# An attention and ternary FFN kernel on eight cores: the value projection of four heads at once, and a new order of the odd heads' tail

## The chip, the cores and the metric

One Trainium2 chip; the program runs on 8 cores at once, each doing its own share without exchanging data. The time is the device time of the slowest core in microseconds (us), from single executions. TensorE is called PE here, its weight loads PEld, VectorE DVE, ScalarE ACT, GpSimd POOL and SyncE (which starts the DMAs) SP.

## The reference

The input x has 2 sequences of 1024 tokens by 512. There are 16 heads of 128, and the hidden layer of the FFN has 1365 rows. `ternary_quant` sets every weight to -s, 0 or s, with s the mean absolute value of the matrix.

```python
def attention(x, W_Q, W_K, W_V, W_O):
    q = einsum('bsd,hed->bhse', x, W_Q); k = ...; v = ...
    scores = where(causal, -1e9, q @ k.T / sqrt(128))
    z = softmax(scores) @ v
    return einsum('bhse,hde->bsd', z, W_O)
def ffn(x, w1, w3, w2):
    g = silu(x @ ternary_quant(w1).T) * (x @ ternary_quant(w3).T)
    return g @ ternary_quant(w2).T
x = x + layernorm(attention(layernorm(x)))
x = x + layernorm(ffn(layernorm(x)))
```

## The kernel before, in words

Each sequence is shared by 4 cores; a core owns 256 of its queries (every fourth token) and computes keys and values of all 1024 tokens. Everything is in the 4-byte float format that PE takes; a factor that must be exact is held as a high part and a low part, and a product is then three matmuls (`TERMS`: high by high, high by low, low by high). ACT writes the high part of a PSUM result and DVE subtracts it to get the low one, so each PE result passes through ACT and then DVE, and frees its PSUM bank when DVE is done.

The work of a head h is a list of named steps, written by hand for each engine: `steps(h)` for PE, `vector_steps(h)` for DVE, `scalar_steps(h)` for ACT (L82 to L140). Semaphores join them. The steps are:

- S (`scores`, L1121): scores of the two query tiles, 9 matmuls of 512 columns. DVE takes the maxima (L914 to L922), ACT the exponentials (L714), and DVE packs them (step P, L926).
- K and Q (`keys` L1079, `queries` L1090): keys of head h+1 in two halves, each 12 matmuls of 512 columns, and queries, 12 of 256.
- T (`transpose_probs`, L1141): the three blocks of weights are transposed. T 0 waits for ACT's exponentials, T 1 for P.
- V (`values`, L1102): values of the first 512 keys only, for a pair of heads. Step ("V", pair, part) is two key tiles of 128 by 256 columns (two heads by 128), 24 matmuls of 256 columns: stationary is a tile of the tokens, moving are the value weights w_v. Part 0 is done in an even head, part 1 in the next odd one, there in two pieces ("half V" and "V").
- Z (`weigh_values`, L1158): weights by values for these keys, 8 matmuls of 512 down to 160 columns.
- Y (`weigh_tokens`, L1183): for the other 512 keys, in odd heads and for both heads of the pair together, the tokens themselves are weighed, in four chunks c of 128 features. ACT and DVE split each (DVE L870 and L872, `split_sums`).
- W (`project_weighed`, L1221): the weighed tokens times w_v are added onto the Z sums of each head, in the bank accum2 for the even head and score1 for the odd one; 4 chunks, each one matmul of 256 and one of 128 columns. ACT (L724) and DVE (L870, L872) then split the sum.
- O (`output`, L1233): that result times the output weights, 3 matmuls of 512 columns; the first two need ACT's high part, the third DVE's low part. DVE adds it into `acc` (L983).

PSUM has eight banks: score0 to 2, tp0 and tp1, accum0 to 2. `RING` (L163) lists the steps that take accum0 and accum1 in turn; `take_turn` waits until the step two places back is evacuated. T uses tp0, tp1 and score0, Y tp0 and tp1.

Between its steps DVE also prepares the ternary weights: the sums of absolute values (L849, 33 of them, heads 1 to 6 without 4) and the cuts (L859 and L861, 22 of them in heads 8 to 13). `ABS_COUNT` and `CUT_COUNT` say how many fall to a head, `ROOM` behind which step of an even or odd head (sums, cuts). POOL makes the low parts of the weights; the two buffers of w_v hold one pair each.

In head 13 the two W come before the last V; the four O of heads 12 and 13 are done in head 15, two ahead of its scores and two behind. After head 15 come the layernorm, the FFN's two products and the last layernorm.

Of the kernel before, what the change touches and what calls it, by code (L numbers as in the profile page):

```python
# [67 lines left out]
ABS_COUNT = {1: 6, 2: 8, 3: 8, 5: 5, 6: 6}  # L68
# [5 lines left out]
CUT_COUNT = {8: 4, 9: 4, 10: 4, 11: 3, 12: 4, 13: 3}  # L74


def in_turn(h, values, weighed):
# [4 lines left out]
def steps(h):  # L82
# [10 lines left out]
    if h == HEADS - 2:  # L93
        return [*s, ("K", h + 1, 0), t[0], ("K", h + 1, 1), t[1], t[2], ("Q", h + 1, 0)]
    pair = h // 2
    if h % 2 == 0:
        return ahead + [("Z", h, 0), ("V", pair + 1, 0)]
    mean = [("M", 0, 0)] if h == MEANS else []
    y = [("Y", pair, c) for c in range(C)]
    return ahead + [y[0], y[1], *mean, ("Z", h, 0), y[2], y[3], ("half V", pair + 1, 1), ("W", h - 1, 0),  # L100
                    *in_turn(h, ("V", pair + 1, 1), ("W", h, 0))] + ([("O", n, t) for n in (h - 1, h) for t in range(QT)] if h < LAST - 2 else [])


def vector_steps(h):
# [43 lines left out]
def is_use(op):  # L148
# [1285 lines left out]
```

## Time and profile before

| what | value |
|---|---|
| median of 3 runs | 359.74 us (359.37 to 360.33) |
| the profiled execution | 359.8 us |
| its span, slowest core (core 6) | 357.9 us (the cores: 356.8 to 357.9) |
| granted PE clock of that core | 0.996 of full speed |
| PE busy | 347.4 us (97% of the span), 2126 matmuls |
| PEld busy | 309.1 us (86%) |
| DVE busy | 263.3 us (74%) |
| ACT busy | 158.2 us (44%) |
| POOL busy | 93.6 us (26%) |

The 1.9 us between the span and the execution's time lie around the first and the last instruction. Matmuls are pipelined, so the duration of one says little; the distance from the start of a group to the start of the next is what it takes. All rows are of core 6. In the timeline a row is the start in us from the span's start, the duration of the group, the engine, line, operation, output and input, shapes and count.

### The profile page before, as it was taken

Reading aid. Unit: us, or ns where it says so; the run is one execution under the profiler, and the core shown is the slowest. Engines: PE = TensorE matmul, PEld = TensorE weight load, DVE = VectorE, ACT = ScalarE, POOL = GpSimd, SP = SyncE. Lnnn points to the kernel's source line nnn. Section 1 sums busy time; section 2 is a strip of 40 time slices with the busy share of each in tenths; the row PEclk is TensorE's granted clock in tenths of the full one; section 3 lists DMA queues with packets and bytes.
Section 4 is the critical chain, followed back from the end, with each engine's and each line's share of the span. In section 5 each row is a group of like instructions: output and inputs, shape, how many; then the busy total and the mean of one; then the engine's idle time right before and its main releaser. Section 6 shows DMA issues by size and latency. Waiting matters only on the chain.

```text
span 357.9 us, 5533 instructions; the slowest of 8 cores (356.8 to 357.9 us)
## 1 busy us (share of the span) xinstructions
PE 347.4 (97%) x2126; PEld 309.1 (86%) x2126; DVE 263.3 (74%) x563; ACT 158.2 (44%) x333; POOL 93.6 (26%) x83
## 2 busy tenths in 40 slices
PE   6899999999999999999999999999999999999993
PEld 6888989898989898889988998889898989978882
DVE  4974495879774766856697779776977758878983
ACT  1484672446236533644363635363437245333320
POOL 3362841241224032304222403240243101211000
PEclk9999999999999999999999999999999999999998
DMA  6997385120394120212022201211031200920001
GB/s 172 330 275 200 92 264 148 59 76 14 90 302 113 57 88 7 82 60 89 2 68 79 55 34 60 88 31 59 1 90 38 52 0 13 280 65 0 0 2 59
DMA packets 9098, 32.14 MB, mean 90 GB/s; under 512 B 1136, under 2 KB 1264, under 8 KB 8304
## 3 DMA queue, kind: packets, MB, share of 16 engines
q1 hardware_dynamic: 9072, 31.79, 29.8%
q8 instruction: 17, 0.28, 0.3%
q14 instruction: 9, 0.07, 0.1%
HBM read 31.26 MB, written 0.52 MB: 89 GB/s over the span
## 4 chain that ended last, share of the span: by engine, by line
PE 92%; DVE 3%; DMA 2%; POOL 1%; issue 1%; ACT 0%; SPq 0%; POOLq 0%; DVEq 0%
PE score L1085 12%; PE accum L1085 12%; PE accum L1115 12%; PE score L1137 9%; PE accum L1097 6%; PE tp L1202 6%; PE score L1340 4%; PE tp L1155 4%; PE accum L1250 3%; PE tp L1250 3%; PE accum L1366 3%; PE tp L1204 3%; PE accum L1177 2%; PE score L1177 2%; DMA ternary_f<-x 2%; PE accum L1228 2%
## 5 line engine op out<-in xcount | busy, mean ns | idle before, releaser
L577 POOL TENSOR_TENSOR w_kqo<-raw_kqo,w_kqo 128x512 fp32r<-128x512 f32 x16 | 20.7, 1295 | 129.7 <-ACT w_kqo L654 129.7
L714 ACT ACTIVATE probs<-score,small 128x512 f32<-128x512 f32 x48 | 32.8, 686 | 48.3 <-DVE small L914 33.1
L1115 PE MATMUL accum<-w_v,tokens 128*128 128x256 f32 x384 | 50.7, 286 | 0.0
L1085 PE MATMUL score<-tokens,w_kqo 128*128 128x512 f32 x192 | 47.9, 398 | 0.0
L1115 PEld LDWEIGHTS accum<-w_v,tokens 128*128 128x128 f32 x384 | 47.3, 191 | 0.2 <-issue 0.2
L1085 PE MATMUL accum<-tokens,w_kqo 128*128 128x512 f32 x192 | 46.4, 390 | 0.0
L1085 PEld LDWEIGHTS accum<-tokens,w_kqo 128*128 128x128 f32 x192 | 36.0, 188 | 7.7 <-DVE w_kqo L795 0.2
L1085 PEld LDWEIGHTS score<-tokens,w_kqo 128*128 128x128 f32 x192 | 34.9, 188 | 6.7
L567 POOL TENSOR_TENSOR w_kqo<-raw_kqo,w_kqo 128x1024 fp32r<-128x1024 f32 x14 | 33.6, 2400 | 13.9 <-ACT w_kqo L650 13.9
L1137 PE MATMUL score<-keys,qt 128*128 128x512 f32 x144 | 35.8, 391 | 0.1
L587 POOL TENSOR_TENSOR w_v<-raw_v,w_v 128x1024 fp32r<-128x1024 f32 x7 | 16.8, 2406 | 61.3 <-ACT w_v L661 61.3
L1202 PE MATMUL tp<-by_rows 128*128 128x512 f32 (+1 forms) x116 | 31.8, 339 | 0.0
L1137 PEld LDWEIGHTS score<-keys,qt 128*128 128x128 f32 x144 | 26.5, 188 | 5.6 <-DVE keys L810 0.5
L1097 PE MATMUL accum<-tokens,w_kqo 128*128 128x256 f32 x192 | 26.7, 288 | 0.0
L1204 PE MATMUL tp<-by_rows 128*128 128x256 f32 (+1 forms) x116 | 26.7, 249 | 0.0
L810 DVE TENSOR_TENSOR keys<-score,keys 128x512 fp32r<-128x512 f32 x16 | 11.1, 692 | 20.6 <-ACT keys L666 20.6
L932 DVE TENSOR_TENSOR by_rows<-tp,by_rows 128x512 fp32r<-128x512 f32 x32 | 22.0, 688 | 5.2 <-ACT by_rows L720 5.2
L1097 PEld LDWEIGHTS accum<-tokens,w_kqo 128*128 128x128 f32 x192 | 23.8, 189 | 0.4 <-issue 0.4
L810 DVE TENSOR_TENSOR values<-accum,values 128x512 fp32r<-128x512 f32 x16 | 11.0, 690 | 17.3 <-ACT values L666 17.3
L729 ACT ACTIVATE y_rows<-tp 128x256 fp32r<-128x256 f32 x29 | 11.2, 385 | 27.8 <-PE tp L1204 27.8
L1202 PEld LDWEIGHTS tp<-by_rows 128*128 128x128 f32 x116 | 21.8, 188 | 1.5
L666 ACT ACTIVATE values<-accum 128x512 fp32r<-128x512 f32 x16 | 9.5, 602 | 29.9 <-PE accum L1115 29.9
(165 smaller groups left out, 719.0 us busy)
## 6 DMA issues: line engine op xcount, KB each, us to landing
raw_kqo<-wkqo SPq DMA_DIRECT2D x14, 512.0 KB, 3.6
ternary_f<-w SPq DMA_DIRECT2D x2, 2816.0 KB, 11.5
raw_kqo<-wkqo SPq DMA_DIRECT2D x18, 256.0 KB, 2.7
raw_v<-wv SPq DMA_DIRECT2D x7, 512.0 KB, 3.6
ternary_f<-x SPq DMA_DIRECT2D x8, 256.0 KB, 7.1
ternary_f<-w SPq DMA_DIRECT2D x1, 1536.0 KB, 11.2
tokens_f<-w SPq DMA_DIRECT2D x1, 1536.0 KB, 8.7
ternary_f<-w SPq DMA_DIRECT2D x1, 1280.0 KB, 8.3
```

The lines of the kernel that those rows point to most:

```text
L567: nc.gpsimd.tensor_tensor(w_kqo[:, n % 2, 1, 0:2 * D], raw_kq(n), f32(w_kqo[:, n % 2, 0, 0:2 * D]), ALU.subtract).then_inc(s_kq, 1)
L577: nc.gpsimd.tensor_tensor(w_kqo[:, n % 2, 1, 2 * D:3 * D], raw_kqo[:, 2 * D:3 * D], f32(w_kqo[:, n % 2, 0, 2 * D:3 * D]), ALU.subtract).th ...
L714: nc.scalar.activation(probs[:, PLACES[n]:PLACES[n] + HALF], score[n][:, :], ACT.Exp, bias=negmax[:, t:t + 1], scale=1.0 if n == 1 else -1 ...
L810: nc.vector.tensor_tensor(lo, src, f32(hi), ALU.subtract).then_inc(s_acc_free, 1)
L932: nc.vector.tensor_tensor(lo, t_bank(op[2]), f32(hi), ALU.subtract).then_inc(s_t_free, 1)
L1085: ins = nc.tensor.matmul(bank(op)[:, :], w_kqo[:, head % 2, a, c * E:(c + 1) * E], xnt[:, b, c, half_of(half)], start=(c == 0 and n == 0), ...
L1097: ins = nc.tensor.matmul(dst, w_kqo[:, head % 2, a, D + c * E:D + (c + 1) * E], own[:, b, c, :, 0:OWN], start=(c == 0 and n == 0), stop=(c ...
L1115: ins = nc.tensor.matmul(bank(op)[:, k * 2 * E:(k + 1) * 2 * E], xnt[:, a, c, q_tile(2 * part + k)], w_v[:, pair % 2, b, c * 2 * E:(c + 1) ...
L1137: ins = nc.tensor.matmul(score[tile + half][:, :], qt[:, a, q_tile(tile)], kt[:, b, half_of(half)], start=(n == 0), stop=(n == 2))
L1202: nc.tensor.matmul(sums[:, :, first:P], x_rows[:, 0, j, q_tile(c)], p[:, :, q], start=(j == 0), stop=False)
L1204: ins = nc.tensor.matmul(sums[:, 0:2, first:P], x_rows[:, 1, j, q_tile(c)], p[:, 0:2, q], start=False, stop=(j == HK - 1))
L1250: ins = nc.tensor.matmul(bank(op)[:, :], zt[:, h % 2, a, z_tile(t)], w_kqo[:, (h + 1) % 2, b, 2 * D:3 * D], start=(n == 0), stop=(n == 2))
```

## The change

From head 4 on, V is done for four heads at once. In heads 4, 8 and 12 stand four V steps, ("V", pair, QUAD + j), one for each key tile j, each 12 matmuls of 512 columns (four heads by 128) with the w_v of both pairs as moving operand; they lie between T 2 and the second K. The other heads from 2 on have no V. The values of heads 0 to 3 are made as before. `v_low` now holds four heads.

In odd heads from 3 on the order of PE is Y 0 to Y 3, Z, and then W chunk by chunk with a wait for each chunk: chunks 0, 1, 2 of the even head, chunk 0 of the odd one, chunk 3 of the even one, chunks 1, 2, 3 of the odd one. Y 2 gets the bank score0, and Y 3 takes tp0 as soon as Y 0 is evacuated. The O steps of a pair of heads' two tiles are interleaved: both tiles' first two matmuls, then the third of each. In head 13 no V is left behind W; O (12, 0) moves from head 15 to head 14, between its two S steps. DVE's sums and cuts get other places and counts: 4 sums behind T 2 in heads 1 and 3, and in head 8 and 12 cuts behind each V.

```diff
-ABS_COUNT = {1: 6, 2: 8, 3: 8, 5: 5, 6: 6}
+ABS_COUNT = {1: 8, 2: 6, 3: 8, 5: 5, 6: 6}
-CUT_COUNT = {8: 4, 9: 4, 10: 4, 11: 3, 12: 4, 13: 3}
+QUAD = 2
+CUT_COUNT = {8: 8, 9: 1, 10: 2, 11: 1, 12: 8, 13: 2}
+def values_in(h):
+    if h < 2:
+        return [("V", 1, h)]
+    return [("V", h // 2, QUAD + j) for j in range(HK)] if h % 4 == 0 else []
+def outputs(h):
+    return [("O", n, t) for n in (h - 1, h) for t in range(QT)] if h < LAST - 2 else []
...
     if h == HEADS - 2:
-        return [*s, ("K", h + 1, 0), t[0], ("K", h + 1, 1), t[1], t[2], ("Q", h + 1, 0)]
+        return [s[0], ("O", h - 2, 0), s[1], ("K", h + 1, 0), t[0], ("K", h + 1, 1), t[1], t[2], ("Q", h + 1, 0)]
...
     if h % 2 == 0:
-        return ahead + [("Z", h, 0), ("V", pair + 1, 0)]
+        return ahead[:-1] + values_in(h) + [ahead[-1], ("Z", h, 0)]
...
-    return ahead + [y[0], y[1], *mean, ("Z", h, 0), y[2], y[3], ("half V", pair + 1, 1), ("W", h - 1, 0),
-                    *in_turn(h, ("V", pair + 1, 1), ("W", h, 0))] + ([("O", n, t) for n in (h - 1, h) for t in range(QT)] if h < LAST - 2 else [])
+    return ahead + mean + [*y, ("Z", h, 0), ("W", h - 1, 0), ("W", h, 0)] + outputs(h)
...
-ROOM = ({("S", 2): (4, 2), ("K", 1): (4, 2)},
-        {("S", 2): (4, 2), ("T", 2): (2, 0), ("Y", 3): (2, 1), ("W", 0): (0, 1)})
+ODD = {("S", 2): (4, 1), ("T", 2): (4, 1)}
+ROOM = ({("S", 2): (0, 1), ("V", QUAD): (0, 2), ("V", QUAD + 1): (0, 2), ("V", QUAD + 2): (0, 2), ("V", QUAD + 3): (0, 1)},
+        ODD, {("S", 2): (4, 1), ("K", 1): (2, 1)}, ODD)
...
+                if part >= QUAD:
+                    for c in range(C):
+                        for n, (a, b) in enumerate(TERMS):
+                            ins = nc.tensor.matmul(bank(op).rearrange("p (l e) -> p l e", l=2),
+                                                   xnt[:, a, c, q_tile(part - QUAD)],
+                                                   w_v[:, :, b, c * 2 * E:(c + 1) * 2 * E], start=(c == 0 and n == 0),
+                                                   stop=(c == C - 1 and n == 2))
+                    ins.then_inc(s_acc, 1)
+                    return
...
-                elif pair < PAIRS - 1 and c >= 2:
-                    pe.wait_ge(s_y_free, C * pair + c - 1)
+                elif pair < PAIRS - 1 and c == C - 1:
+                    pe.wait_ge(s_y_free, C * pair + 1)
...
+            def project_weighed(pair, order):
+                for lane, c in order:
+                    pe.wait_ge(s_y_free, C * pair + c + 1)
...
+            def output_pair(h):
+                output(("O", h, 0), range(0, 2))
+                output(("O", h, 1), range(0, 2))
+                output(("O", h, 0), range(2, 3))
+                output(("O", h, 1), range(2, 3))
...
+                        project_weighed(h // 2, [(0, 0), (0, 1), (0, 2), (1, 0), (0, 3), (1, 1), (1, 2), (1, 3)])
```

How PE's instructions stand in an odd head, here head 3, from the V piece ahead of W on (L1115 is V, L1228 and L1229 are W; accum2 is the even head's bank, score1 the odd one's; rows with the same text follow each other where the chunks do). Before:

```order
L1115 MATMUL accum1<-w_v,tokens 128x256 [waits s_acc_free,s_v]
L1115 MATMUL accum1<-w_v,tokens 128x256 x11
L1228 MATMUL accum2<-y_rows,w_v 128x2x128 [waits s_y_free]
L1229 MATMUL accum2<-y_rows,w_v 128x128
L1228 MATMUL accum2<-y_rows,w_v 128x2x128
L1229 MATMUL accum2<-y_rows,w_v 128x128
L1228 MATMUL accum2<-y_rows,w_v 128x2x128
L1229 MATMUL accum2<-y_rows,w_v 128x128
L1228 MATMUL accum2<-y_rows,w_v 128x2x128
L1229 MATMUL accum2<-y_rows,w_v 128x128
L1115 MATMUL accum1<-w_v,tokens 128x256 x12
L1228 MATMUL score1<-y_rows,w_v 128x2x128 [waits s_y_free]
```

And now the same W, which follows the last matmul of Z (L1249 and L1250 are W):

```order
L1249 MATMUL accum2<-y_rows,w_v 128x2x128 [waits s_y_free]
L1250 MATMUL accum2<-y_rows,w_v 128x128
L1249 MATMUL accum2<-y_rows,w_v 128x2x128 [waits s_y_free]
L1250 MATMUL accum2<-y_rows,w_v 128x128
L1249 MATMUL accum2<-y_rows,w_v 128x2x128 [waits s_y_free]
L1250 MATMUL accum2<-y_rows,w_v 128x128
L1249 MATMUL score1<-y_rows,w_v 128x2x128 [waits s_y_free]
L1250 MATMUL score1<-y_rows,w_v 128x128
L1249 MATMUL accum2<-y_rows,w_v 128x2x128 [waits s_y_free]
L1250 MATMUL accum2<-y_rows,w_v 128x128
L1249 MATMUL score1<-y_rows,w_v 128x2x128 [waits s_y_free]
L1250 MATMUL score1<-y_rows,w_v 128x128
```

The two V pieces are gone, and the eight pieces of W are in one run, each with a wait.

PE at the end of head 13 and in head 14, before (L1115 is the last V, L1137 the scores):

```order
L1115 MATMUL accum0<-w_v,tokens 128x256 x12
L1137 MATMUL score0<-keys,qt 128x512 [waits s_t_free,s_acc_free]
L1137 MATMUL score0<-keys,qt 128x512 x2
L1137 MATMUL score1<-keys,qt 128x512 [waits s_acc_free]
L1137 MATMUL score1<-keys,qt 128x512 x2
L1137 MATMUL score2<-keys,qt 128x512 [waits s_acc_free]
L1137 MATMUL score2<-keys,qt 128x512 x2
```

And now, behind the last W (L1171 is the scores, L1280 O (12, 0)):

```order
L1171 MATMUL score0<-keys,qt 128x512 [waits s_t_free,s_acc_free]
L1171 MATMUL score0<-keys,qt 128x512 x2
L1280 MATMUL tp0<-w_kqo,zt 128x512 [waits s_o,s_z_hi]
L1280 MATMUL tp0<-w_kqo,zt 128x512
L1280 MATMUL tp0<-w_kqo,zt 128x512 [waits s_acc_free]
L1171 MATMUL score1<-keys,qt 128x512 [waits s_acc_free]
L1171 MATMUL score1<-keys,qt 128x512 x2
L1171 MATMUL score2<-keys,qt 128x512 [waits s_acc_free]
L1171 MATMUL score2<-keys,qt 128x512 x2
```

The V has gone from between W and the scores, and O (12, 0) stands between the first S and the second.

## Rows read from the trace of the kernel before

**Rows 1.** The page: the chain that ended last, its shares of the span by engine.

```profile
PE 92%; DVE 3%; DMA 2%; POOL 1%; issue 1%; ACT 0%; SPq 0%; POOLq 0%; DVEq 0%
```

**Rows 2.** The page: the value matmuls (busy us, mean ns of one | idle before).

```profile
L1115 PE MATMUL accum<-w_v,tokens 128*128 128x256 f32 x384 | 50.7, 286 | 0.0
```

**Rows 3.** Timeline (start us, duration), PE: keys, transposes, values, scores around head 4.

```profile
105.37 2.88 PE L1085 MATMUL accum<-tokens,w_kqo 128*128 128x512 f32 x12
108.09 0.63 PE L1155 MATMUL tp<-identity,probs 128*128 128x128 f32 x4
...
114.47 3.06 PE L1115 MATMUL accum<-w_v,tokens 128*128 128x256 f32 x24
117.37 2.23 PE L1137 MATMUL score<-keys,qt 128*128 128x512 f32 x9
```

**Rows 4.** Timeline, PE, tail of head 5: tokens, Z, tokens, values, outputs.

```profile
127.32 0.39 PE L1202 MATMUL tp<-by_rows 128*128 128x512 f32 x1
...
129.41 0.48 PE L1177 MATMUL score<-by_rows,values 128*128 128x512 f32 x1
...
130.66 0.43 PE L1202 MATMUL tp<-by_rows 128*128 128x512 f32 x1
...
132.79 1.68 PE L1115 MATMUL accum<-w_v,tokens 128*128 128x256 f32 x12
...
137.68 1.60 PE L1250 MATMUL tp<-w_kqo,zt 128*128 128x512 f32 x6
```

**Rows 5.** Timeline, head 3: first tokens (PE); sums, keys, first token split (DVE).

```profile
90.16 0.39 PE L1202 MATMUL tp<-by_rows 128*128 128x512 f32 x1
...
89.52 1.26 DVE L849 TENSOR_REDUCE small<-ternary_f 128x1 f32<-128x512 f32 x2
...
90.99 0.69 DVE L810 TENSOR_TENSOR keys<-score,keys 128x512 fp32r<-128x512 f32 x1 [0.21 <-ACT keys L666]
...
91.78 0.42 DVE L870 TENSOR_TENSOR rest<-tp,y_rows 128x256 f32<-128x256 f32 x1
92.24 0.42 DVE L872 TENSOR_TENSOR y_rows<-tp,rest 128x256 fp32r<-128x256 f32 x1
```

**Rows 6.** Timeline, PE, queries and transposes: head 4, then head 8; DVE's cuts and packing, head 8.

```profile
108.47 1.69 PE L1097 MATMUL accum<-tokens,w_kqo 128*128 128x256 f32 x12
110.00 0.60 PE L1155 MATMUL tp<-identity,probs 128*128 128x128 f32 x4
...
183.12 1.66 PE L1097 MATMUL accum<-tokens,w_kqo 128*128 128x256 f32 x12
184.72 0.63 PE L1155 MATMUL tp<-identity,probs 128*128 128x128 f32 x4
...
181.64 0.48 DVE L859 TENSOR_SCALAR is_less<-ternary_f,small 128x512 f32<-128x512 f32 x1
...
184.01 0.55 DVE L926 TENSOR_TENSOR probs<-probs 128x384 f32<-128x384 f32 x1
```

**Rows 7.** Timeline, heads 13 and 14: projections, values, scores (PE); splits (ACT, DVE).

```profile
283.54 0.38 PE L1228 MATMUL accum<-y_rows,w_v 128*128 128x256 f32 x1
...
285.44 1.65 PE L1115 MATMUL accum<-w_v,tokens 128*128 128x256 f32 x12
286.92 2.23 PE L1137 MATMUL score<-keys,qt 128*128 128x512 f32 x9
...
284.71 0.39 ACT L724 ACTIVATE zt<-accum 128x256 fp32r<-128x256 f32 x1 [2.14 <-PE accum L1229]
...
286.51 0.42 DVE L872 TENSOR_TENSOR zt<-score,rest 128x256 fp32r<-128x256 f32 x1
```

**Rows 8.** Timeline, heads 14 and 15: outputs, scores (PE); split of the queries (DVE).

```profile
296.92 0.86 PE L1250 MATMUL tp<-w_kqo,zt 128*128 128x512 f32 x3
...
298.30 2.00 PE L1137 MATMUL score<-keys,qt 128*128 128x512 f32 x8
...
297.53 0.42 DVE L807 SCALAR_TENSOR_TENSOR qt<-accum,qt 128x256 fp32r<-128x256 f32 x1
```

More of the change, by code:

```diff
@@ L135, in scalar_steps @@
         order.append(("kq", h + 2, 0))
+    if h % 2 == 0 and h:
+        return order + values_in(h) + [("K", h + 1, 1)]
     order.append(("K", h + 1, 1))
-    if h % 2 == 0:
-        return order + ([("nat", 0, n) for n in range(HK)] if h == 0 else []) + [("V", h // 2 + 1, 0)]
-    order += [*y, ("W", h - 1, 0), *in_turn(h, ("V", h // 2 + 1, 1), ("W", h, 0))]
+    if h == 0:
+        return order + [("nat", 0, n) for n in range(HK)] + values_in(h)
+    order += [*y, ("W", h - 1, 0), *values_in(h), ("W", h, 0)]
     return order + ([("v", (h + 3) // 2, 0)] if (h + 3) // 2 < PAIRS else [])
@@ L327, in bank @@
                 return accum[RING.index(op) % 2]
+            if kind == "V":
+                return accum[2]
             if kind == "K":
@@ L1103, in values @@
                 pair, part = op[1], op[2]
-                if 0 in key_tiles:
+                if part == QUAD:
+                    pe.wait_ge(s_acc_free, done(("O", 2 * pair - 1, 1)))
+                elif 0 in key_tiles:
                     take_turn(op)
+                if part >= QUAD:
+                    for c in range(C):
[6 more added lines that the diff above has]
+                    return
                 for k in key_tiles:
@@ L1145, in transpose_probs @@
                     pe.wait_ge(s_acc_free, done(("O", h - 2, part)))
-                elif h == LAST and part < 2:
+                elif h == LAST - 1 + part and part < 2:
                     pe.wait_ge(s_acc_free, done(("O", LAST - 3 + part, 0)))
@@ L1160, in weigh_values @@
                 pair, lane = h // 2, h % 2
-                pe.wait_ge(s_acc_free, done(("V", pair, 1)))
+                pe.wait_ge(s_acc_free, done(("V", pair, 1) if pair < 2 else ("V", h // 4 * 2, QUAD + HK - 1)))
                 pe.wait_ge(s_t_free, 3 * h + (1 if h >= HEADS - 2 and t == 1 else 3))
@@ L1188, in weigh_tokens @@
                     pe.wait_ge(s_rows, HK)
-                elif pair < PAIRS - 1 and c >= 2:
-                    pe.wait_ge(s_y_free, C * pair + c - 1)
+                elif pair < PAIRS - 1 and c == C - 1:
+                    pe.wait_ge(s_y_free, C * pair + 1)
+                elif c == 2 and 2 * pair + 1 == MEANS:
+                    pe.wait_ge(s_acc_free, done(("M", 0, 0)))
                 sums = bank(op).rearrange("p (g q) -> p g q", q=P)
```

92 lines of the change are left out of this document (43 added, 49 removed).

## The prediction

> **What bounds the kernel.** I read the page first, then PE's timeline by the distances between the starts of its groups, then DVE's and ACT's timelines where PE waits for them. The chain that ended last lies on PE for 92% [rows 1], and between the start-up and head 15 PE hardly stops: what counts is the sum of PE's distances, and each wait that is put between them. The value matmuls are the largest group, 384 of them with 256 columns [rows 2]; their duration of 286 ns overlaps with the next, so their price is taken from the distances. In head 4, 24 of them take from 114.47 to 117.37, 2.90 us, 120.8 ns each; 12 matmuls of 512 columns (keys) take from 105.37 to 108.09, 2.72 us, 226.7 ns each [rows 3]. Twice 120.8 is 241.6, so a matmul of 512 columns saves 14.9 ns against the two that it replaces.
>
> A result counts as no change within 0.3% (1.08 us), about what a measurement of this kernel can tell.
>
> **The change, part by part.**
>
> *V leaves the even heads.* Six steps of 2.90 us (heads 2 to 12) go [rows 3]: -17.40. The scores then follow Z, whose last matmul has only 160 columns. Two chunks of Y take 2.09 behind the keys and then, behind Z, two more take 2.13 [rows 4]; I charge that 0.04 for a start behind Z, six times: +0.24.
>
> *V comes in heads 4, 8 and 12.* Twelve groups of 12 matmuls with 512 columns, 2.72 each [rows 3]: +32.64. Their moving operand is two runs of 256 columns in place of one of 512; the trace has no such matmul. The queries are the nearest: their moving operand lies in runs of 32 columns, and 12 of 256 columns take 1.53 us [rows 6], 127.5 ns each, 6.7 more than V's. So the two runs cost between nothing and 2 x 6.7 ns each, 1.9 us for 144. I take nothing: the queries stand behind a transpose of 128 columns, and a start behind a short matmul is worth that 0.08 by itself, as V's first piece in head 13 shows (1.56 against 1.48, below).
>
> *The tail of the odd heads.* Before, from Y 0 at 127.32 to the first O at 137.68 it is 10.36 us, with both pieces of V and both W in it; Y and Z are 5.47 of this (127.32 to 132.79) [rows 4]. Now the tail is Y, Z and W. The W of both heads without V between them are there to be read in head 13: 283.54 to 285.44, 1.90 us [rows 7]. The order Y Y Y Y Z costs perhaps 0.04 more than Y Y Z Y Y, so 7.41. Five heads (3, 5, 7, 9, 11) save 10.36 - 7.41 = 2.95: -14.75. In head 13 the two W stood together already; there V's last piece, 285.44 to 286.92 (1.48), goes [rows 7], and its first, which I put at 1.56 from the tail of head 5: 10.36 less 5.47, less 1.90 of W, leaves 2.99 to 3.05 for both pieces. With the 0.04: -3.00.
>
> These four together are -2.27. Six pairs had cost 6 x 5.95 = 35.7 and now cost 32.64; 0.8 of the 3.06 is given back, mostly because W used to start behind a V and end ahead of one.
>
> *Fewer cuts behind S.* In head 8, T 1 follows the start of the queries by 1.60 us (183.12 to 184.72), in head 4, without cuts, by 1.53. In head 8 DVE does two cuts, from 181.64 to 184.01, 1.19 each, then P until 184.56, and T 1 starts 0.16 later [rows 6]: P is what it waits for. With one cut P is free to run before. Heads 8, 10 and 12: 3 x 0.08 = -0.24. That gives -2.51 without waits.
>
> *The cuts behind V* (head 8, seven of them). Per V, DVE has 0.69 of evacuation (as for the keys [rows 5]) and 2 x 1.19 = 3.07 us, against 2.72 on PE. The lag grows by 0.35 each and is about 1 at the last; the V two places back has 2.72 of slack for its bank, and Z has the 2.72 of the keys ahead of it. Nothing. The second pair's w_v is wanted earlier than before by the keys and Z, but ACT and POOL make it right behind W of the head before, with S, K, Q and T between: nothing. No DMA is added, and SP's queue and POOL's keep their order.
>
> *Wait 1: Y 3 on Y 0's bank, head 3.* Y 3 now takes tp0. Y 0 starts at 90.16, so Y 3 could start 2.09 + 1.07 later, at 93.32. DVE's sums start at 89.52 and take 0.61 each (1.26 for two with the overlap); four end at 91.95, the keys at 92.56, the first split (two parts 0.46 apart, 0.42 long) at 93.44 [rows 5], and PE can start 0.16 later, 93.60: +0.25. In the other odd heads at most one sum or cut stands there, and DVE is done in time.
>
> *Wait 2: O behind W, five heads.* The fifth of the eight pieces of W ends the even head's sum, at 5/8 of 1.90, 1.19 us. In head 13 ACT started 0.22 after the fourth piece (284.49; 284.71) and took 0.39 [rows 7], so now its high part is there at 1.19 + 0.22 + 0.39 = 1.80, and with the lag of 0.16 PE can start O at 1.96, against 1.90. Five times 0.05: +0.25. DVE's two parts end 0.88 later, at 2.68, with lag 2.84; the third matmul of O comes at 1.96 + 4 x 0.227 = 2.87: nothing, but nothing to spare. Before, V covered this. Queued behind PE's wait are the next head's scores.
>
> *Wait 3: S in head 14.* Its second S writes score1, where W of head 13 lay. That is evacuated at 286.93, 1.49 behind W's end, with lag 1.65 [rows 7]. Before, V (1.48) and the first S (0.68) covered it; now the first S and O (12, 0), 1.36: +0.29.
>
> *Wait 4: S in head 15.* It needs DVE's split of the queries, which ended at 297.95, 1.03 behind the queries' end at 296.92 [rows 8]; with lag 1.19. Two O (1.38 until 298.30) covered it, now one of 0.69: +0.50. The O itself has only moved.
>
> *M in head 7* stands ahead of Y now. Its sum is ready a head earlier, and DVE's four small steps fit ahead of the first split: nothing.
>
> The sum: -2.51 + 0.25 + 0.25 + 0.29 + 0.50 = -1.22. From the execution's 359.8 that is 358.6; the median lies 0.06 lower, so **358.5 us**.
>
> A rule against this. I found a fixed cost per matmul of 2 x 120.8 - 226.7 = 14.9 ns [rows 3]. The Trainium skill (TensorE: Matmul & The Clock Gate, section "Back-to-back issue gap") puts an isolated matmul at its columns over 2.4 GHz plus 2.5 ns. By that the 144 replaced pairs save 0.36 us in place of 2.15. This trace does not agree: both groups are long and without a wait.
>
> **The rivals.**
>
> - *The waits are hidden.* If the lag after DVE is shorter than 0.16, or the start of PE overlaps it, waits 1 to 4 are worth half or less: -1.9 to -2.5, 357.2 to 357.9. For it: all four are computed from the ends of rows. Against: T 1 shows that lag in full.
> - *More waits of the same kind.* The heads without V (2, 6, 10) give DVE 2.9 us less, and heads 2 and 6 keep six sums, 6 x 0.61 = 3.7 us. If each such head and the one behind it, and each odd tail, loses another 0.1 to 0.15, some 1.0 us is given back: 359.5. For it: T 1 already hangs on P. Against: DVE's evacuation of V, now gone, stood where the sums now end.
> - *512 columns are no cheaper.* If the two runs in the moving operand, or a fixed cost that is not there in this place, take the 14.9 ns away, V's 144 matmuls save nothing against 288: -1.22 + 2.15 = +0.93, 360.7, still within 0.3%. The distances in [rows 3] speak against it. By the Trainium skill's rule above it would be 360.3.
> - *The odd tail becomes a chain (the other side, slower).* Place: W to O in the five odd heads and W in 13. If DVE gets to the splits of Y late, PE waits in W's fifth piece, then ACT and DVE run behind PE, and each O waits. Y 3 is split some 1.5 us behind its end; between lie Z (1.25) and four pieces of W (0.95), so the slack is 0.7. Only a slip beyond that costs: with 1.2, 0.5 a head, 6 x 0.5 = 3.0, 361.5. It decides from 0.4 a head on. For it: DVE is 74% busy and the tail is now shorter than ever. Against: a split takes 0.88 of each 1.07 that PE needs for a chunk, so DVE keeps up.
>
> **How the numbers follow.** My forecast gets 0.50; its own range, from the waits' ends (each could be 0 or double), is 357.9 to 359.2, and two thirds of it lie beyond 0.3%. The hidden waits get 0.20, more waits 0.17, no cheaper V 0.05, the chain 0.08. Faster is two thirds of the first (0.33) and all of the second: 0.53. Within 0.3%: 0.17 + 0.17 + 0.05 = 0.39. Slower: 0.08. The range of 357.2 to 360.2 takes in all but the chain and most of the case of no cheaper V.
>
> **What would show it.** V as 144 matmuls of 512 columns plus 96 of 256, a group of 12 in 2.72. From Y 0 to the first O 7.4 to 7.5 in odd heads, 7.7 in head 3. Heads 4, 8 and 12 some 8 us longer than before, heads 2, 6 and 10 2.9 shorter. In head 14 a gap of 0.3 ahead of the second S, in head 15 of 0.5 ahead of the first. T 1 1.53 behind the queries in heads 8, 10 and 12. I am wrong if a V group takes over 2.8, if a tail takes over 7.7 in heads 5 to 11, or if S to T in heads 2, 3, 6 or 7 is longer than before.

## The result, and the profile of the changed kernel

The changed kernel takes 358.76 us (median of 22 runs, 358.3 to 359.65), the kernel before 359.7 us beside it. The ratio is 0.9972, with a 95% interval of 0.9965 to 0.998: 1.0 us faster, 0.28%. The forecast was 358.5 us, 1.2 us faster. That is close, but of its terms one was wrong by 0.9 us, and smaller errors of the other sign made good for most of it. By the prediction's own threshold for no change, 0.3%, the measured 0.28% lies just inside, where 1.2 us would have lain outside. Executions in which the cores of a die ran at a lower clock, and which took some per cent longer, are left out of every median and ratio in this document.

The profiled execution took 358.9 us (span 357.1 us; all rows of it below are of core 3). On its page, first the chain that ended last, then two groups of matmuls (busy us, mean ns of one | idle before, and what ended it):

```profile
PE 90%; DVE 4%; DMA 1%; POOL 1%; ACT 1%; issue 1%; SPq 0%; POOLq 0%; DVEq 0%
...
L1134 PE MATMUL accum<-w_v,tokens 128*128 128x512 f32 x144 | 33.5, 391 | 0.0
...
L1237 PE MATMUL tp<-by_rows 128*128 128x512 f32 (+1 forms) x88 | 24.7, 342 | 0.7 <-DVE y_rows L895 0.7
```

144 value matmuls of 512 columns have taken the place of 288 of 256 [rows 2]. PE's share of the chain went from 92% [rows 1] to 90% and DVE's from 3% to 4%, a hint that PE now waits for DVE somewhere. The second group names one place, 0.7 us in a single wait: a matmul of Y waits for the second part of a split of Y (L895). There was no such wait before.

Where the time went is read from the distances between the first scores of one head and of the next, on PE's timeline. Predicted is what the terms of the sum make of each row; the last column is measured less predicted.

| heads | predicted | measured | off by |
|---|---|---|---|
| 2, 6, 10 (V gone) | -8.66 | -8.87 | -0.21 |
| 4, 8, 12 (four V in, one pair out) | +23.90 | +23.75 | -0.15 |
| 3, 5, 7, 9, 11 (V gone from the tail, waits 1 and 2) | -14.25 | -14.32 | -0.07 |
| 13 (V gone from the tail) | -3.00 | -2.09 | **+0.91** |
| 14, up to the scores of 15 (waits 3 and 4) | +0.79 | +0.79 | 0.00 |
| 1 | 0 | -0.15 | -0.15 |
| sum | -1.22 | -0.89 | +0.33 |

Head 4, PE's timeline (start us, duration), answers to [rows 3]; the DVE rows are the low parts of the values:

```profile
104.75 11.16 PE L1134 MATMUL accum<-w_v,tokens 128*128 128x512 f32 x48
115.75 2.88 PE L1108 MATMUL score<-tokens,w_kqo 128*128 128x512 f32 x12
...
108.42 0.69 DVE L833 TENSOR_TENSOR values<-accum,values 128x512 fp32r<-128x512 f32 x1 [1.38 <-ACT values L689]
111.14 0.69 DVE L833 TENSOR_TENSOR values<-accum,values 128x512 fp32r<-128x512 f32 x1 [2.03 <-ACT values L689]
```

Four groups take 11.00 us from start to start, and DVE gets one every 2.72 us (111.14 less 108.42), which is the price that the prediction took for 12 matmuls of 512 columns; the first start, behind a short transpose, costs the rest.

The tail of head 5, answering to [rows 4]: Y 0, Y 3, Z, W, O.

```profile
129.63 0.39 PE L1237 MATMUL tp<-by_rows 128*128 128x512 f32 x1
...
132.82 0.48 PE L1237 MATMUL tp<-by_rows 128*128 128x512 f32 x1
...
133.91 0.48 PE L1210 MATMUL score<-by_rows,values 128*128 128x512 f32 x1
...
135.17 0.32 PE L1249 MATMUL accum<-y_rows,w_v 128*128 128x256 f32 x1
...
136.99 1.65 PE L1280 MATMUL tp<-w_kqo,zt 128*128 128x512 f32 x6
138.48 1.55 PE L1280 MATMUL accum<-w_kqo,zt 128*128 128x512 f32 x6
```

From Y 0 to O it is 136.99 - 129.63 = 7.36 us (10.36 before). The tails of heads 3, 5, 7, 9, 11 and 13 are 7.44, 7.36, 7.44, 7.36, 7.36 and **8.28** us. Y 3 starts 3.19 us behind Y 0 here. In head 13 it starts 4.09 behind (277.17 to 281.26). DVE, GpSimd and PE there:

```profile
276.56 0.47 DVE L882 TENSOR_SCALAR is_less<-ternary_f,small 128x512 f32<-128x512 f32 x1
276.59 2.68 POOL L590 TENSOR_TENSOR w_kqo<-raw_kqo,w_kqo 128x1024 fp32r<-128x1024 f32 x1 [0.95 <-ACT w_kqo L673]
...
277.06 2.76 DVE L884 SCALAR_TENSOR_TENSOR ternary<-ternary_f,small,is_less 128x512 fp32r<-128x512 f32 x1
277.17 0.39 PE L1237 MATMUL tp<-by_rows 128*128 128x512 f32 x1
...
279.74 0.68 DVE L833 TENSOR_TENSOR keys<-score,keys 128x512 fp32r<-128x512 f32 x1
...
280.34 0.41 DVE L893 TENSOR_TENSOR rest<-tp,y_rows 128x256 f32<-128x256 f32 x1
...
280.78 0.42 DVE L895 TENSOR_TENSOR y_rows<-tp,rest 128x256 fp32r<-128x256 f32 x1
...
281.26 0.50 PE L1237 MATMUL tp<-by_rows 128*128 128x512 f32 x1 [0.74 <-DVE y_rows L895]
```

Read it from below: Y 3 (281.26) waits 0.74 us for DVE's split of Y 0, which holds the same bank. The split waited for the keys' low part, and that for the second part of the cut (L884), which took **2.76 us**, from 277.06 to 279.82. On this line the view of one line's instructions gives:

```profile
L884 DVE SCALAR_TENSOR_TENSOR ternary<-ternary_f,small,is_less x22: 750/751/2759, 175.7 to 277.1; 128x512 fp32r<-128x512 f32 x22
```

Minimum, median, maximum in ns: 21 of these 22 took 0.75 us. GpSimd's instruction beside the long one lasted from 276.59 to 279.27, 2.68 us in place of its usual 2.40, and the cut's part ends 0.55 us behind it. The long part is there on all eight cores (2.76 to 2.77 us). In the kernel before, no cut of head 13 stood behind T 2: two followed S 2 and one the split of Y 3, at 283.4, 5 us behind the end of the same GpSimd instruction. The change put one behind T 2, and so beside it.

Heads 14 and 15, answering to [rows 7, 8]: PE, then the DVE parts that it waits for.

```profile
285.45 0.91 PE L1171 MATMUL score<-keys,qt 128*128 128x512 f32 x3
286.20 0.86 PE L1280 MATMUL tp<-w_kqo,zt 128*128 128x512 f32 x3
287.10 1.66 PE L1171 MATMUL score<-keys,qt 128*128 128x512 f32 x6
288.60 2.90 PE L1108 MATMUL accum<-tokens,w_kqo 128*128 128x512 f32 x12
...
296.53 0.86 PE L1280 MATMUL accum<-w_kqo,zt 128*128 128x512 f32 x3
297.62 2.33 PE L1171 MATMUL score<-keys,qt 128*128 128x512 f32 x9 [0.23 <-DVE qt L830]
...
286.62 0.42 DVE L895 TENSOR_TENSOR zt<-score,rest 128x256 fp32r<-128x256 f32 x1
...
297.15 0.42 DVE L830 SCALAR_TENSOR_TENSOR qt<-accum,qt 128x256 fp32r<-128x256 f32 x1
```

Three matmuls of 512 columns take 0.68; from the O at 286.20 to the second scores it is 0.90, a wait of 0.22, and from the O at 296.53 to the scores 1.09, a wait of 0.41. DVE's parts end at 287.04 and 297.57, and PE starts 0.06 and 0.05 us later.

### The profile page after: what moved, and what is told of

Read it like the earlier page. It is cut to its first block, busy times and chain, and to the rows that moved or that the text cites. A ratio compares the mean times of both kernels' runs of the same rounds, so it can differ in the third digit from the quotient of the medians.

```text
span 357.1 us, 5275 instructions; the slowest of 8 cores (355.6 to 357.1 us)
## 1 busy us (share of the span) xinstructions
PE 346.1 (97%) x1982; PEld 301.5 (84%) x1982; DVE 264.1 (74%) x563; ACT 158.5 (44%) x333; POOL 93.8 (26%) x83
## 4 chain that ended last, share of the span: by engine, by line
PE 90%; DVE 4%; DMA 1%; POOL 1%; ACT 1%; issue 1%; SPq 0%; POOLq 0%; DVEq 0%
PE accum L1108 12%; PE score L1108 12%; PE accum L1134 9%; PE score L1171 9%; PE accum L1120 6%; PE score L1376 4%; PE tp L1237 4%; PE tp L1189 4%; PE accum L1280 3%; PE tp L1280 3%; PE accum L1402 3%; PE accum L1210 2%; PE tp L1239 2%; PE score L1210 2%; PE accum L1149 2%; PE accum L1249 2%
## 5 line engine op out<-in xcount | busy, mean ns | idle before, releaser
L1171 PE MATMUL score<-keys,qt 128*128 128x512 f32 x144 | 36.5, 396 | 0.3 <-DVE qt L830 0.2
L1134 PE MATMUL accum<-w_v,tokens 128*128 128x512 f32 x144 | 33.5, 391 | 0.0
L1171 PEld LDWEIGHTS score<-keys,qt 128*128 128x128 f32 x144 | 26.2, 188 | 6.7 <-DVE qt L830 0.7
L1134 PEld LDWEIGHTS accum<-w_v,tokens 128*128 128x128 f32 x144 | 26.8, 188 | 5.5
L955 DVE TENSOR_TENSOR by_rows<-tp,by_rows 128x512 fp32r<-128x512 f32 x32 | 22.0, 688 | 9.7 <-ACT by_rows L743 9.5
L1237 PE MATMUL tp<-by_rows 128*128 128x512 f32 (+1 forms) x88 | 24.7, 342 | 0.7 <-DVE y_rows L895 0.7
L833 DVE TENSOR_TENSOR keys<-score,keys 128x512 fp32r<-128x512 f32 x16 | 11.0, 689 | 16.9 <-ACT keys L689 16.9
L743 ACT ACTIVATE by_rows<-tp 128x512 fp32r<-128x512 f32 x32 | 19.1, 599 | 9.1 <-PE tp L1189 8.0
L833 DVE TENSOR_TENSOR values<-accum,values 128x512 fp32r<-128x512 f32 x16 | 10.9, 686 | 14.4 <-ACT values L689 14.4
L872 DVE TENSOR_REDUCE small<-ternary_f 128x1 f32<-128x512 f32 x33 | 20.4, 676 | 0.0
L1239 PE MATMUL tp<-by_rows 128*128 128x256 f32 (+1 forms) x88 | 20.3, 249 | 0.0
```

The source lines that it names most:

```text
L833: nc.vector.tensor_tensor(lo, src, f32(hi), ALU.subtract).then_inc(s_acc_free, 1)
L955: nc.vector.tensor_tensor(lo, t_bank(op[2]), f32(hi), ALU.subtract).then_inc(s_t_free, 1)
L1134: ins = nc.tensor.matmul(bank(op).rearrange("p (l e) -> p l e", l=2), xnt[:, a, c, q_tile(part - QUAD)], w_v[:, :, b, c * 2 * E:(c + 1) * ...
L1171: ins = nc.tensor.matmul(score[tile + half][:, :], qt[:, a, q_tile(tile)], kt[:, b, half_of(half)], start=(n == 0), stop=(n == 2))
L1237: nc.tensor.matmul(sums[:, :, first:P], x_rows[:, 0, j, q_tile(c)], p[:, :, q], start=(j == 0), stop=False)
L1239: ins = nc.tensor.matmul(sums[:, 0:2, first:P], x_rows[:, 1, j, q_tile(c)], p[:, 0:2, q], start=False, stop=(j == HK - 1))
```

## The experiments

Theory A: the cut's second part reads two inputs from SBUF (L884: the weights and is_less) and GpSimd's low part reads SBUF as well; they exclude each other, and DVE waits until GpSimd is through. Theory B: the loads of x that SP issues at that time in head 13 are to blame, and slow whatever DVE does then. Theory C: the place behind T 2 collides with something else. The other runs measure the parts of the change. Where a result of a kernel is set against the changed kernel, that is its 358.76 us. The kernel before took 359.7 us beside it and 359.8 to 360.0 beside the experiments, so the ratios compare better than the medians. Rows are of the slowest core of a run unless said.

### The cut of head 13 elsewhere

```diff
-ODD = {("S", 2): (4, 1), ("T", 2): (4, 1)}
+ODD = {("S", 2): (4, 2), ("T", 2): (4, 1)}
```

> Head 13's second cut stands behind S 2 with the first, not behind T 2. In the changed kernel the second part of that cut (two inputs in SBUF) took 2.76 us against 0.75 on all eight cores, while POOL's 128x1024 low part ran beside it, and Y 3 then waited 0.74 us for DVE. Theory A (DVE and POOL exclude each other for this operation): no cut lasts over 0.76, Y 3 in head 13 does not wait, head 13 is 0.9 us shorter (17.4 from S to S), ratio to the kernel before about 0.9945 to 0.995, where the changed kernel has 0.9972. Theory B (the transfers of x's own rows, which SP starts in that head, slow DVE down): the long operation stays in head 13, on whatever DVE does 9 us into the head, and the time stays.

358.08 us (6 runs), ratio to the kernel before 0.9948 (0.9929 to 0.9967). Head 13 takes 17.37 us in place of 18.28, its tail 7.36, and every L884 0.75 us; no other head changed. GpSimd's instruction in head 13 is back at its usual length (start us, duration):

```profile
277.16 2.39 POOL L590 TENSOR_TENSOR w_kqo<-raw_kqo,w_kqo 128x1024 fp32r<-128x1024 f32 x1 [0.94 <-ACT w_kqo L673]
```

So it is this cut in this place. A and C both stand. B as it was expected, a long instruction on whatever DVE does then, does not: SP issues the same loads from 276.62 on, and DVE's low part of the keys beside them (and beside GpSimd) takes 0.69. Only a B that hits nothing but the cut is left.

### More cuts in the same place

A cut each is moved from heads 8 and 12 to heads 9 and 11, where it falls behind T 2, too.

```diff
-CUT_COUNT = {8: 8, 9: 1, 10: 2, 11: 1, 12: 8, 13: 2}
+CUT_COUNT = {8: 7, 9: 2, 10: 2, 11: 2, 12: 7, 13: 2}
```

> Cuts behind T 2 in heads 9 and 11 too (one fewer behind the last V in heads 8 and 12). Theory A: each of heads 9, 11 and 13 has one cut part of about 2.7 us and a wait of 0.7 to 0.8 of Y 3; heads 9 and 11 last 0.9 us longer each, +1.8 us against the changed kernel, ratio about 1.002. Theory B (head 13's transfers): heads 9 and 11 have cut parts of 0.75 and keep their length, ratio 0.997.

361.13 us (9 runs), ratio 1.0033 (1.0021 to 1.0046): 2.4 us above the changed kernel by the medians, 2.2 by the ratios, for two cuts of 1.2 us that are only moved. Heads 9 and 11 grew by 0.9 us each, to 21.15, and their tails are 8.28 and 8.30; these 1.8 us are what the rows show of it. Head 9, DVE, GpSimd and PE:

```profile
203.02 2.69 POOL L590 TENSOR_TENSOR w_kqo<-raw_kqo,w_kqo 128x1024 fp32r<-128x1024 f32 x1 [0.94 <-ACT w_kqo L673]
...
203.49 2.77 DVE L884 SCALAR_TENSOR_TENSOR ternary<-ternary_f,small,is_less 128x512 fp32r<-128x512 f32 x1
...
207.70 0.50 PE L1237 MATMUL tp<-by_rows 128*128 128x512 f32 x1 [0.73 <-DVE y_rows L895]
```

The same picture to within 0.01 us, in heads where SP issues loads of weights but none of x: B falls.

### GpSimd's instruction elsewhere

DVE keeps the order of the changed kernel; only GpSimd is held back in head 13, until the split of Y 0 is through.

```diff
                 pool.wait_ge(s_kq_hi, n)
+                if n == LAST:
+                    pool.wait_ge(s_y_free, C * (PAIRS - 2) + 1)
```

> DVE's order is that of the changed kernel, so in head 13 the cut still stands behind T 2; only GpSimd's low part of head 15's keys' and queries' weights (L590, 2.4 to 2.7 us) is held back until DVE has split Y 0 of head 13, some 3.5 us later. Theory A (the cut's second part and GpSimd's instruction exclude each other): L884 in head 13 is back at 0.75 us, Y 3 waits for nothing, the tail of head 13 is 7.36 and head 13 takes 17.37 us, as where the cut itself was moved; median 358.0, 0.25% under the changed kernel. Theory C (it is the cut's place behind T 2, which collides with something else than GpSimd): L884 stays at 2.77 us, the tail at 8.28, the time at 358.8.

358.38 us (5 runs, 357.46 to 358.51), ratio 0.9956 (0.9942 to 0.997). The cut stands behind T 2 and takes its usual time (core 0; with two lines more in the file, L884 is L886):

```profile
275.68 0.47 DVE L884 TENSOR_SCALAR is_less<-ternary_f,small 128x512 f32<-128x512 f32 x1
276.18 0.75 DVE L886 SCALAR_TENSOR_TENSOR ternary<-ternary_f,small,is_less 128x512 fp32r<-128x512 f32 x1
```

Head 13 takes 17.37 us and its tail is 7.36. C falls. Moving either partner away cures both, and bringing them together in another head brings it back: it is shown that the long part needs both at the same time. That it comes from the two inputs in SBUF was not varied by itself. The rows speak for it, as DVE's parts with one input in PSUM keep their length beside GpSimd (0.69 for the keys above).

### 256 columns again

The four V of heads 4, 8 and 12 stay where they are, but each is made of 24 matmuls of 256 columns.

```diff
-                    for c in range(C):
-                        for n, (a, b) in enumerate(TERMS):
+                    for l in range(2):
+                        for c in range(C):
+                            for n, (a, b) in enumerate(TERMS):
...
-                                                   w_v[:, :, b, c * 2 * E:(c + 1) * 2 * E], start=(c == 0 and n == 0),
+                                                       w_v[:, l, b, c * 2 * E:(c + 1) * 2 * E], start=(c == 0 and n == 0),
```

> The values of four heads in the same places, but each key tile in 2 x 12 matmuls of 256 columns in place of 12 of 512. If the gain is the fixed cost of 144 matmuls, each key tile takes 2.90 in place of 2.73, heads 4, 8 and 12 are 0.65 to 0.75 longer each, together +2.1 us, and the time is 1.0 to 1.3 above the kernel before, ratio 1.003. If the gain came from the order alone, the time stays at 0.997.

360.92 us (12 runs), ratio 1.0025 (1.0013 to 1.0038). Heads 4, 8 and 12 take 22.61 us each in place of 22.00, 21.98 and 22.02; no other head moved. PE in head 4:

```profile
104.70 11.75 PE L1135 MATMUL accum<-w_v,tokens 128*128 128x256 f32 x96
116.28 1.09 PE L1108 MATMUL score<-tokens,w_kqo 128*128 128x512 f32 x4
```

11.58 us for 96 narrow ones, 120.6 ns each, against 11.00 for 48 wide ones: 12 ns for each pair that becomes one, 1.8 us over the three heads. The medians differ by 2.2. The wide matmuls are what makes this change pay: without them it is slower than the kernel before.

### Z between the Y again

```diff
-    return ahead + mean + [*y, ("Z", h, 0), ("W", h - 1, 0), ("W", h, 0)] + outputs(h)
+    return ahead + mean + [y[0], y[1], ("Z", h, 0), y[2], y[3], ("W", h - 1, 0), ("W", h, 0)] + outputs(h)
```

> Undoes one part of the change: in the odd heads from 3 on Z stands between Y 1 and Y 2 again, with everything else as in the changed kernel. Theory A (Z behind the Y parts is what covers the splits of Y 2 and Y 3): Y 3 waits for Y 0's split of the same bank no more, but W's products by chunk 2 and 3 wait for the splits of Y 2 and Y 3; Y 3's split ends about 1.5 us behind Y 3's end, and its chunk is wanted about 0.95 us behind it, so 0.4 to 0.5 us of wait in each of the six odd heads from 3 to 13 (in head 13 the long cut costs more on top): tails 7.8 to 7.9 instead of 7.36, median 361 to 362. Rival: W by chunk is late enough by itself, tails stay at 7.4 and the median at 358.8; then Z's place was worth nothing.

361.8 us (4 runs), ratio 1.0055 (1.0039 to 1.0071). The tails are 8.00 to 8.09 us in all six odd heads. In head 5, PE, then the last split of Y on DVE:

```profile
137.17 0.38 PE L1249 MATMUL accum<-y_rows,w_v 128*128 128x256 f32 x1 [0.41 <-DVE y_rows L895]
...
136.69 0.42 DVE L895 TENSOR_TENSOR y_rows<-tp,rest 128x256 fp32r<-128x256 f32 x1
```

The product with chunk 3 waits for the split of Y 3, which ends at 137.11. The expected loss was 0.4 to 0.5 us a head; it is 0.64, of which the view shows 0.41 as idle. Head 13 alone is shorter than in the changed kernel (18.00 against 18.28): its Y 3 no longer waits for the long cut, since Z covers it there.

### O one after the other

```diff
-                    elif op[0] == "O" and op[1] >= LAST - 3:
+                    elif op[0] == "O":
                         output(op)
-                    elif op[0] == "O" and op[2] == 0:
-                        output_pair(op[1])
```

> Undoes another part: O's steps of heads 3 to 11 one after the other instead of the two first terms of both row tiles before the two third terms. The third term needs DVE's low part of W. Theory A: the low part is ready 0.8 to 0.95 us behind W's end, the third term would be wanted at 0.45, so 0.3 to 0.5 us of wait twice (heads h-1 and h share one W step, so once) per odd head from 3 to 11: median 360.3 to 361.3. Rival: DVE's part is ready in time and nothing moves (358.8).

360.82 us (6 runs), ratio 1.003 (1.0018 to 1.0041). Heads 3 to 11 are 0.38 to 0.42 us longer each, 1.97 us together, against 2.06 between the medians. Head 5:

```profile
136.99 0.68 PE L1280 MATMUL tp<-w_kqo,zt 128*128 128x512 f32 x2
137.85 1.20 PE L1280 MATMUL tp<-w_kqo,zt 128*128 128x512 f32 x4 [0.18 <-DVE zt L895]
...
137.38 0.42 DVE L895 TENSOR_TENSOR zt<-accum,rest 128x256 fp32r<-128x256 f32 x1
```

Two matmuls take 0.45, so the third could start at 137.44 and starts at 137.85. The view names 0.18 of this as idle, since a group's modelled end reaches over the gap; the distance of the starts gives 0.41. O's third term hangs on DVE's low part, as predicted, and taking two of the other row tile's terms first hides it.

### W of the even head first, alone and with the cut moved

```diff
-                        project_weighed(h // 2, [(0, 0), (0, 1), (0, 2), (1, 0), (0, 3), (1, 1), (1, 2), (1, 3)])
+                        project_weighed(h // 2, [(lane, c) for lane in range(2) for c in range(C)])
```

> W in odd heads from 3 on: the four chunks of the even head, then the four of the odd one, the rest as changed. My sum had 0.05 us a head for the first O's wait for ACT's high part because the even head's sum ends in the fifth of eight pieces; now it ends in the fourth. O starts without that wait (six O in 1.45 and not 1.49), so -0.04 to -0.05 in heads 3, 5, 7, 9, 11, -0.2 in all. Rival: chunk 3 of the even head now comes 0.23 earlier, and if Y 3's split is late, W waits, worst in head 13 (up to +0.3) and nothing elsewhere.

Only two runs of the first measurement count, 358.75 and 358.77 us, too few for a ratio. It was taken again:

> W's products of the even head before those of the odd one, alone, timed again because the first measurement gave too few comparable runs. Expected from the heads' lengths there (0.05 us shorter in each of five heads): 358.5 us, 0.3 us under the changed kernel, which a measurement of five rounds hardly tells from it; odd heads 20.17 to 20.26 (head 7: 20.45), O's third terms as before, since the low part of W's odd head is the one that ends last in either order.

358.89 us (6 runs), ratio 0.9966 (0.9954 to 0.9978), which cannot be told from the changed kernel's 0.9972. The odd heads from 3 to 11 are 0.04 to 0.08 us shorter each in both profiles, as the even head's sum ends one piece of W earlier. But it is not the wait that the edit was meant to remove. From Y 0 to the first O it is 7.36 us in head 5 in either order. Head 5 of the changed kernel, ACT's high part and the weight loads of O's third terms, and then O in this run:

```profile
136.50 0.38 ACT L747 ACTIVATE zt<-accum 128x256 fp32r<-128x256 f32 x1 [2.00 <-PE accum L1250]
137.91 0.31 PEld L1280 LDWEIGHTS tp<-w_kqo,zt 128*128 128x128 f32 x2 [0.21 <-issue]
...
136.97 1.60 PE L1280 MATMUL tp<-w_kqo,zt 128*128 128x512 f32 x6
138.42 1.53 PE L1280 MATMUL accum<-w_kqo,zt 128*128 128x512 f32 x6
```

In the changed kernel ACT is through at 136.88, and O starts at 136.99, 0.06 behind the last matmul of W, as it does here, where ACT is through 0.34 ahead: PE does not wait for the high part. The six matmuls of the even head take 1.49 there and 1.45 here. The 0.05 lies at the third terms: there DVE's low part, their stationary operand, is ready at 137.80 and loaded from 137.91 on, after a pause of 0.21, and the sixth matmul comes 0.28 behind the fifth where 0.23 is usual. Here the loads have no such pause.

Then this edit with head 13's cut moved, and, in another kernel, a third edit on top, which covers wait 4 by doing O (13, 0) ahead of the scores of head 15:

```diff
-        return [("O", h - 3, 1), s[0], s[1], ("O", h - 2, 0), ("O", h - 2, 1), ("Z", h - 1, 0), ("Z", h - 1, 1), t[0], t[1], t[2],
+        return [("O", h - 3, 1), ("O", h - 2, 0), s[0], s[1], ("O", h - 2, 1), ("Z", h - 1, 0), ("Z", h - 1, 1), t[0], t[1], t[2],
```

> Three edits at once: the cut of head 13 behind S 2, W's products of the even head before those of the odd one, and in head 15 the step O(13, 0) moved ahead of the first scores, where PE waits 0.41 us for the low part of the queries. Expected: head 13 at 17.37 (-0.92), the odd heads 3 to 11 0.04 to 0.07 shorter each (-0.25), and the scores of head 15 start 1.37 us instead of 1.09 us behind O(12, 1) with no wait, while the rest of head 15 comes 0.3 to 0.4 us earlier. Median 357.3 (357.0 to 357.7), ratio to the kernel before 0.993. Rival for the last edit: the transposes of head 15 then wait for the exponentials, which start later by 0.3 us, and only the first two edits count (357.6 to 357.7).

357.73 us (5 runs), ratio 0.9939 (0.9926 to 0.9952). The expected 357.3 is missed; the rival of the expectation, in which only the first two edits count, had 357.6 to 357.7.

> The kernel with the three edits without its third: head 13's cut behind S 2 and W's even head first, but O(13, 0) back behind the scores of head 15. In the kernel with all three, head 14 grew by 0.20 us to 12.37 and the stretch of head 15 from its scores to the filler transposes shrank from 6.30 to 6.02 us, so the third edit gave 0.08 us: PE's wait for the low part of the queries turned into one for the packed exponentials (0.33 us). Expected here: head 13 at 17.37, heads 3 to 11 at 20.2 to 20.45, head 14 at 12.1 to 12.2, PE's wait for L830 in head 15 back; 357.8 us, the same as with the third edit to within what is measured. If the third edit gave its 0.4 us instead, this kernel takes 358.1.

358.02 us (6 runs), ratio 0.9942 (0.9931 to 0.9954). By the median alone this is nearer to the 358.1 of a third edit that is worth its 0.4 us, but the kernel before took 360.04 beside it and 359.77 beside the kernel with three edits. By the ratios the third edit is worth 0.1 us, and the intervals overlap, so nothing measurable lies between two edits and three. The rows of PE in head 15 with all three show why:

```profile
296.14 0.85 PE L1280 MATMUL tp<-w_kqo,zt 128*128 128x512 f32 x3
296.83 2.22 PE L1171 MATMUL score<-keys,qt 128*128 128x512 f32 x9
...
302.28 0.63 PE L1189 MATMUL tp<-identity,probs 128*128 128x128 f32 x4 [0.33 <-DVE probs L949]
```

The scores start without a wait, 0.69 behind O. But the exponentials had been covered by the same O, and T 1 now waits 0.33 us for the packed ones. From the start of head 14 to the step B of head 15, transposes that only fill PE's time, it is 18.39 us in place of 18.47. Wait 4 was turned into another one. With two or three edits the kernel beats both, by 0.6% against the kernel before.

## Why the prediction was right, and which step failed

**V in heads 4, 8 and 12** (predicted 2.72 a group, nothing for the two runs in the moving operand): right, 2.72 on DVE's side, 11.00 for four with the first start. Undone, the wide matmuls cost 1.8 us of PE's distances; 144 times the 14.9 ns of [rows 3] made 2.15. The gain for a pair was 12 ns here, 14.9 in the estimate. The first start, 0.12 a head, is the one thing that the 2.72 left out; by it the first group takes 2.84, over the 2.8 that was named as a sign of being wrong, and the other three 2.72. The rival that 512 columns are no cheaper falls.

**V out of the even heads and the odd tails**: right in place and nearly in size. Heads 2, 6 and 10 came out 0.07 shorter each than predicted, the tails of heads 5, 9 and 11 at 7.36 where 7.41 with wait 2 made 7.46. The 1.90 us for W, read in head 13, had a wait in it (see head 1 below); W takes 1.82 in head 5 now. In the odd heads S to T is 4.85 us for 4.79 before, another sign of being wrong by the letter, but most of it is the start of the scores behind Z that the prediction had priced at 0.04: their second matmul comes 0.27 behind the first, and it was 0.23.

**The step that failed** is in wait 1: "In the other odd heads at most one sum or cut stands there, and DVE is done in time." It counted the cut of head 13 at 1.2 us, as in [rows 6], and did not look at what GpSimd does beside it. That part of the cut took 2.76 us, Y 3 waited, and head 13 gained 2.09 us where 3.00 was predicted. That is the one large error, 0.91 us. The rows for it were there: in the kernel before no second part of a cut ever ran beside GpSimd, so 0.75 us was its price alone, while the order of the changed kernel puts it behind T 2, where GpSimd makes head 15's weights. The same trace even has the effect once. L938 adds one column of sums to another, both in SBUF; first the view of that line, then GpSimd's row and DVE's in head 15:

```profile
L938 DVE TENSOR_TENSOR small<-small x16: 150/150/1242, 38.0 to 306.2; 128x1 f32<-128x1 f32 x16
...
306.19 1.28 POOL L577 TENSOR_TENSOR w_kqo<-raw_kqo,w_kqo 128x512 fp32r<-128x512 f32 x1 [3.52 <-ACT w_kqo L654]
306.24 1.24 DVE L938 TENSOR_TENSOR small<-small 128x1 f32<-128x1 f32 x1
```

The addition took 1.24 us for its usual 0.15 and ended 0.01 behind GpSimd. Cores 0 and 7 show the same; on cores 2 and 5 it began 0.05 to 0.11 us before GpSimd's instruction and took 0.15. The Trainium skill (SBUF — State Buffer, section "Who interferes with whom") states that a VectorE instruction with two SBUF inputs contends with a GpSimd instruction that reads SBUF, that the ports which the two share are an exclusive lock, and that the order of issue decides who is blocked. The rows agree: 1.24 us for 0.15 behind GpSimd's start and 0.15 ahead of it, and in the changed kernel 2.76 us for 0.75. Of these 0.75, 0.55 came behind GpSimd's end, and of the 0.15 only 0.01; what DVE gets done ahead of that end, no run shows.

**Wait 1 in head 3** (predicted 0.25): 0.06. Y 3 starts 3.25 us behind Y 0 there, 3.19 in head 5. The mechanism is there, the size was wrong. The larger half of it is the lag: I took 0.16 us from DVE's end to PE's start, read at T 1. DVE was also through 3.20 us behind Y 0's start and not 3.28. In front of Y, W, O and the scores it is 0.05 to 0.06 (281.20 to 281.26, 287.04 to 287.10, 297.57 to 297.62, and in two of the experiments 137.11 to 137.17 and 137.80 to 137.85). Only in front of the transposes of T 1 is it larger (302.14 to 302.28 in the kernel with three edits). The trace of the kernel before shows the shorter lag too, at the start of W, below.

**Waits 3 and 4** (predicted 0.29 and 0.50): 0.22 and 0.41 of waiting, by the same lag; the two starts of the scores around the O in head 14 took 0.18 more than scores in a row, which I had not counted, so that the sum of both is 0.79 as predicted, partly by luck.

**Wait 2** (predicted 0.05 a head): the wait for ACT's high part does not exist, as O starts 0.11 us behind ACT's end and 0.06 behind W, the distance that W's pieces have too. What the other order of W gives back, 0.04 to 0.08 a head, lay at O's third terms, which the prediction had at nothing with nothing to spare. The size came out by luck. That they have nothing to spare was right: one after the other, they lose 0.41 a head.

**Fewer cuts behind S**: T 1 follows the queries by 1.50 us in heads 8 and 10 and by 1.53 in head 12, where 1.53 was predicted.

**Head 1** lost 0.15 us that the prediction did not have. It keeps its V, and the rows show a wait that is gone. DVE's last split of Y and PE, first in the kernel before, then in the changed one:

```profile
59.42 0.42 DVE L872 TENSOR_TENSOR y_rows<-tp,rest 128x256 fp32r<-128x256 f32 x1
58.35 1.68 PE L1115 MATMUL accum<-w_v,tokens 128*128 128x256 f32 x12
59.90 0.38 PE L1228 MATMUL accum<-y_rows,w_v 128*128 128x256 f32 x1
...
58.55 1.68 PE L1149 MATMUL accum<-w_v,tokens 128*128 128x256 f32 x12
60.07 0.28 PE L1249 MATMUL accum<-y_rows,w_v 128*128 128x256 f32 x1
```

Before, W waited for the splits of all four chunks: the last ended at 59.84, and W started at 59.90, in each odd head 0.05 us behind that end. Now its first matmul waits for the first chunk alone. V's first piece takes 1.52 us for the 1.56 before, and the next matmul follows W's first after 0.12 us for 0.22, 0.14 together. The prediction had put all the extra time of V's first piece (1.56 against 1.48) down to the start behind a short matmul; half of it was this wait.

**Small slips.** Three terms are not what their own figures give: 93.60 less 93.32 is 0.28 and not 0.25, 1.60 less 1.53 is 0.07 and not 0.08, and 1.96 less 1.90 is 0.06 and not 0.05. With them the sum would have been -1.11.

**The rivals.** The odd tail did not become a chain. In head 13 DVE slipped by 2.0 us, and still W did not wait: PE had lost its time at Y 3 already, by the bank, and behind that the two were in step again. The split of Y 3 ended at 283.87, and W's fifth piece came at 284.53, a slack of 0.66 where 0.7 was predicted. The new order is what gives it: with Z between the Y again it is gone. The waits were smaller than predicted, as the first rival had it, but not gone. Of the further waits that the second rival expected, none came in the heads without V; the one in head 13 is of another kind.

## What to carry to other kernels

When an order of work is changed, look also at what runs on GpSimd beside each VectorE instruction that reads two operands from SBUF: a duration that was read where the two never met is no price for where they do. Matmuls of the longest moving operand pay here even if a head's values have to be made in one lump. A wait that is covered by moving one step ahead often only uncovers what that step had been covering: ask what stood behind it before taking the gain as won.

## What the runs showed of the hardware

- DVE's SCALAR_TENSOR_TENSOR of 128x512 with two SBUF inputs: 0.75 us alone, 2.76 to 2.77 us when it started 0.5 us behind GpSimd's 128x1024 TENSOR_TENSOR of 2.4 us. GpSimd's own one lasted 2.68 us when it started 0.03 behind DVE's TENSOR_SCALAR. DVE's parts with one input in PSUM ran beside GpSimd at their usual length (L833 and L955). Its TENSOR_SCALAR of 128x512 with one input in SBUF took 0.62 to 0.67 us when it started beside GpSimd in the kernel before, 0.48 alone.
- DVE's TENSOR_TENSOR of 128x1 with two SBUF inputs: 0.15 us alone or when it started first, 1.24 us when it started 0.05 us behind GpSimd's 128x512 TENSOR_TENSOR of 1.28 us.
- PE starts 0.05 to 0.06 us behind the end of the DVE part that it waits for; ahead of transposes of the exponentials it was 0.14 to 0.16.
- In long groups a matmul of 512 columns took 227 to 229 ns and one of 256 columns 120.6, the group's first start included.
